# RWKV block: decay in PSUM beside k, scans of 256 columns with the initial value as operand, six state buffers instead of five

**Trace summary.** How to read it: one execution, slowest core, us unless ns; L and a number is a source line. 1 busy time by engine, 2 the same in 40 slices (tenths; PEclk the granted TensorE clock), 3 DMA queues, 4 the chain that set the end, 5 groups by cost and what they waited for, 6 DMA issues and landing times. The chain is left out here.

```text
span 300.5 us, 3148 instructions; the slowest of 8 cores (295.6 to 300.5 us)
## 1 busy us (share of the span) xinstructions
PE 219.2 (73%) x1052; PEld 136.7 (46%) x1052; DVE 220.9 (74%) x277; ACT 73.4 (24%) x198; POOL 155.0 (52%) x121
## 2 busy tenths in 40 slices
PE   5696791924951958487975496197489799889995
PEld 1365671601740535255743262064246547434854
DVE  1662715999399999999079799979999998346512
ACT  1350331302363112011221121012422212105311
POOL 3363750556453769859735297329838366511100
PEclk9699598775695768677988579669958959999999
DMA  7996025554020565510055445484651400000101
GB/s 188 288 323 232 2 61 132 134 171 188 1 70 0 120 167 126 124 43 2 28 131 123 105 108 126 131 230 127 184 151 40 128 9 0 35 0 0 37 4 66
DMA packets 9439, 31.07 MB, mean 103 GB/s; under 512 B 1168, under 2 KB 2832, under 8 KB 8400
## 3 DMA queue, kind: packets, MB, share of 16 engines
q1 hardware_dynamic: 8704, 26.58, 32.5%
q10 hardware_dynamic: 720, 4.30, 4.7%
HBM read 11.94 MB, written 1.05 MB: 43 GB/s over the span
## 5 line engine op out<-in xcount | busy, mean ns | idle before, releaser
L805 DVE TENSOR_TENSOR_SCAN state<-pw,state 128x514 f32<-128x514 f32 x64 | 100.5, 1610 | 19.9 <-ACT state L642 16.6
L931 POOL TENSOR_TENSOR state<-state,pr 128x1024 f32<-128x1024 f32 x32 | 74.4, 2327 | 15.0 <-DVE state L805 13.8
L795 DVE TENSOR_TENSOR state<-state,ps_k 128x1024 f32<-128x1024 f32 x32 | 38.6, 1207 | 7.1 <-DMA state<-v_first 5.5
L936 POOL TENSOR_TENSOR head_rs<-head_var,minus_half 128x16 f32<-128x16 f32 x8 | 25.0, 3128 | 27.3 <-ACT head_var L652 27.3
L461 PE MATMUL ps_y<-state,c_later 128*32 128x256 f32 x256 | 27.0, 507 | 15.4 <-POOL state L931 7.7
L928 POOL COPY c_later<-state 128x4 f32<-128x4 f32 x16 | 5.0, 315 | 37.6 <-DVE state L805 37.6
L476 PE MATMUL ps_f<-fin_y,c_later 128*128 128x256 f32 x16 | 7.6, 570 | 21.3 <-DVE fin_y L824 21.3
L358 PE MATMUL ps_a<-mixed_g,W_Wg 128*128 128x256 f32 x64 | 20.0, 471 | 0.0
L413 PE MATMUL ps_d<-t_stack,mix_w 128*128 128x256 f32 x28 | 8.7, 415 | 14.0 <-issue 9.7
L461 PEld LDWEIGHTS ps_y<-state,c_later 128*32 128x32 f32 x256 | 6.0, 125 | 26.3 <-POOL state L931 9.3
L514 PE MATMUL ps_a<-W_fWr,channel 128*128 128x512 f32 x32 | 17.2, 689 | 0.0
(11 more groups left out here) (105 smaller groups left out, 352.3 us busy)
## 6 DMA issues: line engine op xcount, KB each, us to landing
state<-v_first SPq DMA_DIRECT2D x16, 514.0 KB
state<-xxx SPq DMA_DIRECT2D x16, 514.0 KB
x_all<-in_x SPq DMA_DIRECT2D x4, 256.0 KB, 14.6
W_Wv<-in_Wv ACTq DMA_DIRECT2D x1, 1024.0 KB, 10.1
W_Wk<-in_Wk ACTq DMA_DIRECT2D x1, 1024.0 KB, 10.1
W_Wr<-in_Wr ACTq DMA_DIRECT2D x1, 1024.0 KB, 13.7
W_Wg<-in_Wg ACTq DMA_DIRECT2D x1, 1024.0 KB, 16.3
W_Wo<-in_Wo SPq DMA_DIRECT2D x1, 1024.0 KB, 9.8
```

What stands on the lines that cost most here:

```text
L795: nc.vector.tensor_tensor(four[:, :, 1:N + 1], four[:, :, 1:N + 1], ps_k[par][:, 0:N].unsqueeze(1).to_broadcast([P, Q, N]), ALU.mult)\
L805: nc.vector.tensor_tensor_scan(both, pw[:, par, :, :].rearrange("p q t -> p (q t)"), both, 0.0, ALU.mult, ALU.add).then_inc(scan_set, 1)
L931: nc.gpsimd.tensor_tensor(four[:, :, 0:N], four[:, :, 0:N], pr[:, s % 2, :].unsqueeze(1).to_broadcast([P, Q, N]), ALU.mult).then_inc(rs_se ...
L936: nc.gpsimd.tensor_tensor(head_rs[:, :, :], head_var[:, :, :], minus_half[:, :].rearrange("p (t h) -> p t h", t=TILES), ALU.pow)\
```

**Starting point.**

| | before |
|---|---|
| time, median of 3 runs | 303.77 us |
| the profiled execution's own time | 302.27 us |
| its span, slowest core | 300.5 us |
| VectorE busy | 220.9 us (74%) |
| TensorE busy (matmuls) | 219.2 us (73%) |
| GpSimd busy | 155.0 us (52%) |
| ScalarE busy | 73.4 us (24%) |
| VectorE busy, 75 to 125 us | 43.2 of 50 us |
| VectorE busy, 125 to 155 us | 20.2 of 30 us |
| VectorE busy, 155 to 200 us | 40.6 of 45 us |
| VectorE busy, 200 to 240 us | 38.6 of 40 us |
| VectorE busy, 260 to 300 us | 15.5 of 40 us |
| TensorE busy, 260 to 300 us | 36.0 of 40 us |
| granted TensorE clock, mean, slowest core | 0.818 |

**Task.**

```python
w = time_decay + jnp.tanh(xw @ decay_w1) @ decay_w2
w = jnp.exp(-jnp.exp(w)).reshape(B, L, H, S)
...
def step(s, inp):
    k_l, v_l, w_l, r_l = inp
    a = k_l[..., :, None] * v_l[..., None, :]
    out = jnp.einsum('bhs,bhst->bht', r_l, faaaa * a + s)
    s_new = a + w_l[..., None] * s
    return (s_new, out)
...
y = ((y - gm) * jax.lax.rsqrt(gv + EPS)).reshape(B, L, C) * gn_w + gn_b
x = x + y * g @ Wo.T
xc = _ln(x, ln2_w, ln2_b)
...
rr = jax.nn.sigmoid(xr2 @ fWr.T)
kk = jnp.square(jax.nn.relu(xk2 @ fWk.T))
x = x + rr * (kk @ fWv.T)
```

**Patch.** The decay is written by ScalarE, in a step of its own (`fade`), into columns 256 to 511 of the PSUM bank in which k stands in columns 0 to 255; `pw` and its zeroed columns are gone. Each slot runs four scans of 256 columns, one per sequence, which read the decay from PSUM and take the initial value as a scalar operand straight from `s0`. ScalarE still writes column 0 of `state`, but now only GpSimd's `read` waits for it. The product with k waits for the decay as well, and the k projection of a group waits for all scans of the group two before. `state` has six buffers.

```diff
@@ -34,7 +34,7 @@
 HG = P // HEAD
 Q = 4
 SLOTS = HEAD // Q
-BUFS = 5
+BUFS = 6
 LORA = 32
 QUARTERS = P // LORA
 DECAY = 64
@@ -68,32 +68,32 @@
-        ("mix", 0, "g", 1), ("split_w", 2), ("project", 0, 0, "k"), ("shift", 1, 2), ("slot", 0, 0, 0),
+        ("mix", 0, "g", 1), ("split_w", 2), ("project", 0, 0, "k"), ("fade", 0, 0), ("shift", 1, 2), ("slot", 0, 0, 0),
...
-        ("slot", 0, 0, 3), ("reduce", 0, 0), ("project", 0, 1, "k"), ("read", 0, 0, 2), ("read", 0, 0, 3),
+        ("slot", 0, 0, 3), ("reduce", 0, 0), ("project", 0, 1, "k"), ("fade", 0, 1), ("read", 0, 0, 2), ("read", 0, 0, 3),
...
-        ("slot", 0, 2, 3), ("project", 0, 3, "k"), ("reduce", 2, 1), ("read", 0, 2, 3), ("project", 0, 3, "w"),
+        ("slot", 0, 2, 3), ("project", 0, 3, "k"), ("reduce", 2, 1), ("read", 0, 2, 3), ("project", 0, 3, "w"), ("fade", 0, 3),
...
-        ("project", 1, 0, "w"), ("diagonal", 3), ("slot", 0, 3, 3), ("project", 1, 1, "w"), ("reduce", 3, 1),
+        ("project", 1, 0, "w"), ("fade", 1, 0), ("diagonal", 3), ("slot", 0, 3, 3), ("project", 1, 1, "w"), ("reduce", 3, 1),
...
-        ("slot", 1, 0, 0), ("read", 0, 3, 2), ("project", 1, 1, "k"), ("spread", 2), ("read", 0, 3, 3), ("gated", 2),
+        ("slot", 1, 0, 0), ("read", 0, 3, 2), ("project", 1, 1, "k"), ("fade", 1, 1), ("spread", 2), ("read", 0, 3, 3), ("gated", 2),
...
@@ -185,7 +185,6 @@
         pr, v_rows = (sb(n, [P, 2, N]) for n in ("pr", "v_rows"))
         v_all = [sb("v_first", [P, Q, N + 1]), xxx]
         e_w = sb("e_w", [P, 2, N])
-        pw = sb("pw", [P, 2, 2, N + 1])
         gate = sb("gate", [P, HALVES, G, N])
 
 
@@ -432,7 +431,7 @@
                 at = slice(P * g, P * g + P)
                 if kind == "k":
                     dst, done = ps_k[s % 2], k_full
-                    wait(pe, kv_set, SLOTS * (s - 1))
+                    wait(pe, scan_set, Q * SLOTS * (s - 1))
                     wait(pe, diag_set, s - 1)
                 else:
                     read = {"v": v_set, "w": e_set, "r": r_set, "g": gate_set}[kind]
@@ -623,14 +622,14 @@
                 elif kind == "w":
                     wait(act, w_set, s - 1)
                     nc.scalar.activation(e_w[:, par, :], src, ACT.Exp, bias=vec("time_decay", g)).then_inc(e_set, 1)
-                    act.wait_ge(e_set, s + 1)
-                    wait(act, scan_set, 2 * SLOTS * (s - 1))
-                    if s < 2:
-                        act.wait_ge(consts_set, 4)
-                    nc.scalar.activation(pw[:, par, :, 1:N + 1], e_w[:, par, :].unsqueeze(1).to_broadcast([P, 2, N]),
-                                         ACT.Exp, scale=-1.0).then_inc(w_set, 1)
                 else:
                     nc.scalar.activation(gate[:, b, g, :], src, ACT.Tanh, scale=0.5).then_inc(th_set, 1)
+
+            def fade(b, g):
+                s, par = G * b + g, (G * b + g) % 2
+                act.wait_ge(e_set, s + 1)
+                act.wait_ge(k_full, s + 1)
+                nc.scalar.activation(ps_k[par][:, N:2 * N], e_w[:, par, :], ACT.Exp, scale=-1.0).then_inc(w_set, 1)
 
             def slot(b, g, i):
                 n = SLOTS * (G * b + g) + i
@@ -680,14 +679,14 @@
                 nc.scalar.activation(all_f, all_f, ACT.Square).then_inc(kk_set, 1)
 
             act.dma_start(small["first"][:], dram["first"]).then_inc(small_in["first"], 16)
-            act.wait_ge(consts_set, 4)
+            act.wait_ge(consts_set, 3)
             nc.scalar.activation(unread[:, :], eps[:, :], ACT.Exp)
             for n in BIG[:1]:
                 act.dma_start(W[n][:, :, :], dram[n]).then_inc(big_in[n], 16)
             act.wait_ge(small_in["first"], 16)
             steps = {"turn": turn, "low_rank": low_rank, "split_w": split_w, "split_t": split_t, "decay": decay,
-                     "project": project, "slot": slot, "centre": centre, "variance": variance, "spread": spread,
-                     "gated": gated, "receptance": receptance,
+                     "project": project, "fade": fade, "slot": slot, "centre": centre, "variance": variance,
+                     "spread": spread, "gated": gated, "receptance": receptance,
                      "key": key}
             for stage, *at in order:
                 if stage in steps:
@@ -791,23 +790,21 @@
                 par, four = s % 2, state[:, n % BUFS]
                 dve.wait_ge(v_in[n % BUFS], 16 * (n // BUFS + 1))
                 if i == 0:
-                    dve.wait_ge(k_full, s + 1)
+                    dve.wait_ge(w_set, s + 1)
                 nc.vector.tensor_tensor(four[:, :, 1:N + 1], four[:, :, 1:N + 1],
                                         ps_k[par][:, 0:N].unsqueeze(1).to_broadcast([P, Q, N]), ALU.mult)\
                     .then_inc(kv_set, 1)
-                if i == 0:
-                    dve.wait_ge(w_set, s + 1)
-                dve.wait_ge(first_set, n + 1)
+                if b:
+                    dve.wait_ge(carry_set, SLOTS * g + i + 1)
                 dve.wait_ge(kv_set, n + 1)
-                for e in range(2):
-
-                    both = four[:, 2 * e:2 * e + 2, :].rearrange("p q t -> p (q t)")
-                    nc.vector.tensor_tensor_scan(both, pw[:, par, :, :].rearrange("p q t -> p (q t)"), both, 0.0,
-                                                 ALU.mult, ALU.add).then_inc(scan_set, 1)
+                for q in range(Q):
+                    column = four[:, q, 1:N + 1]
+                    nc.vector.tensor_tensor_scan(column, ps_k[par][:, N:2 * N], column, s0[:, g, i, q:q + 1], ALU.mult, ALU.add)\
+                        .then_inc(scan_set, 1)
 
             def diagonal(s):
                 dve.wait_ge(r_set, s + 1)
-                dve.wait_ge(k_full, s + 1)
+                dve.wait_ge(w_set, s + 1)
                 wait(dve, y_set, s)
                 nc.vector.scalar_tensor_tensor(diag[:, :], pr[:, s % 2, :], vec("faaaa", s % G), ps_k[s % 2][:, 0:N],
                                                ALU.mult, ALU.mult).then_inc(diag_set, 1)
@@ -866,7 +863,6 @@
             nc.vector.memset(eps[:, :], EPS).then_inc(consts_set, 1)
             nc.vector.memset(half[:, :], 0.5).then_inc(consts_set, 1)
             nc.vector.memset(minus_half[:, :], -0.5).then_inc(consts_set, 1)
-            nc.vector.memset(pw[:, :, :, 0], 0.0).then_inc(consts_set, 1)
             steps = {"stats": stats, "norm": norm, "turn": turn, "shift": shift, "low_rank": low_rank, "split_t": split_t,
                      "mix": mix, "project": project, "slot": slot, "diagonal": diagonal, "head_sums": head_sums,
                      "sum_y": sum_y, "spread": spread,
@@ -923,7 +919,8 @@
             def read(b, g, i):
                 s, n = G * b + g, SLOTS * (G * b + g) + i
                 four = state[:, n % BUFS]
-                pool.wait_ge(scan_set, 2 * n + 2)
+                pool.wait_ge(first_set, n + 1)
+                pool.wait_ge(scan_set, Q * n + Q)
                 if b == 0:
                     nc.gpsimd.tensor_copy(s0[:, g, i, :], four[:, :, N]).then_inc(carry_set, 1)
                 if i == 0:
@@ -956,7 +953,7 @@
             pool.wait_ge(small_in["first"], 16)
             for n in (1, 2):
                 nc.gpsimd.tensor_copy(ln[n][:, :, 0], states[:, n - 1, :]).then_inc(ln_edge[n], 1)
-            pool.wait_ge(consts_set, 4)
+            pool.wait_ge(consts_set, 3)
             steps = {"stats": stats, "shift": shift, "split_w": split_w, "mix": mix, "read": read, "variance": variance,
                      "gated": gated, "value": value}
             for stage, *at in order:
```

More of the change, by code:

```diff
@@ L78, in schedule @@
         ("read", 0, 1, 1), ("reduce", 1, 0), ("split_w", 4), ("slot", 0, 1, 2), ("split_t", 1), ("slot", 0, 1, 3),
-        ("read", 0, 1, 2), ("read", 0, 1, 3), ("project", 0, 2, "k"), ("project", 0, 0, "g"), ("project", 0, 1, "g"),
+        ("read", 0, 1, 2), ("read", 0, 1, 3), ("project", 0, 2, "k"), ("fade", 0, 2), ("project", 0, 0, "g"), ("project", 0, 1, "g"),
         ("mix", 1, "w", 0), ("spread", 0), ("gated", 0), ("reduce", 1, 1), ("mix", 1, "w", 1), ("reduce", 1, 2),
@@ L95, in schedule @@
         ("sum_y", 3), ("diagonal", 4), ("centre", 3), ("variance", 3), ("slot", 1, 0, 3), ("reduce", 4, 0),
-        ("project", 1, 2, "w"), ("reduce", 4, 1), ("slot", 1, 1, 0), ("read", 1, 0, 2), ("project", 1, 2, "k"),
+        ("project", 1, 2, "w"), ("reduce", 4, 1), ("slot", 1, 1, 0), ("read", 1, 0, 2), ("project", 1, 2, "k"), ("fade", 1, 2),
         ("spread", 3), ("read", 1, 0, 3), ("gated", 3), ("mix", 1, "g", 0), ("read", 1, 1, 0), ("mix", 1, "g", 1),
@@ L106, in schedule @@
         ("turn", 2, 1), ("blend", "fmaa_k", 0), ("reduce", 6, 0), ("slot", 1, 2, 3), ("diagonal", 6),
-        ("variance", 5), ("read", 1, 2, 2), ("load", 3), ("receptance", 0), ("project", 1, 3, "k"), ("spread", 5),
+        ("variance", 5), ("read", 1, 2, 2), ("load", 3), ("receptance", 0), ("project", 1, 3, "k"), ("fade", 1, 3), ("spread", 5),
```

**Predicted.** VectorE was taken to set the pace between about 47 and 251 us. From 303.8 us: 15 off for scans, 3 for the wait, 1 for the buffer, plus 1 and 2 of costs, giving 288 us, range 279 to 297.

**Outcome.** Faster: a run takes 7.1% less time than it did.

The changed kernel took 282.65 us (median of 4, 281.06 to 283.84) against 303.67 us before (also a median of 4, one run more than in the table of before): a ratio of 0.9288, 95% interval 0.9241 to 0.9335. That is 21.0 us less. The ratios in this document leave disturbed executions out, the medians don't, so the two can differ by up to about half a per cent. The profiled execution took 281.06 us, with a span of 279.1 us.

A forecast was written before the change was run, and what follows sets the result against it.

The forecast's parts named there:

- The main cause: VectorE's scans: GpSimd slows VectorE when both inputs lie in SBUF, so one scan input moves to PSUM.
- The saving in the scans: VectorE's scans: four short ones at 2.76 us replace a mean pair at 3.22 us, saving 15 us over 32 slots.
- hoped-for 20 us: VectorE's scans: overlap of successive short operations, up to 0.1 us, would bring the 15 us saving towards 20 us.
- The wait for the first column: VectorE's 16.6 us of waits for ScalarE's first column vanish; 3 us counted, most passing to the wait for the decay.
- The sixth buffer: State buffers: a sixth helps the few waits for the repeated v, 1 to 2 us; 1 us in the sum.
- The costs: About 1 us for TensorE's later k projection and first products; 2 us of VectorE's saving absorbed by TensorE and GpSimd.
- The last stretch: End of the kernel: the last 50 us are TensorE's and keep their length.
- The way to the other side: Short scans at about 1.0 us, 25 us more of VectorE, 322 us in all; slower by over 2% given 0.05.

**Why the prediction was right, and which of its terms were mis-sized.**

**The main cause.** One of the two scan inputs left SBUF, and with it GpSimd's hold on VectorE. Put back alone (decay in SBUF, all else as changed), it cost 26 us: 308.95 us against 282.65. The scans' busy sum then rose from 85.6 to 115.4 us at an unchanged median (726 and 723 ns). With the decay still in SBUF but most of GpSimd's product left out, the sum fell back to 87.1 us. The forecast had read this from two facts of the profile before: scans with a mean of 1610 ns at a median of 1229, stretched beside GpSimd's operations, and a product on the same tile with one input in PSUM that never left 1.19 to 1.22 us. Both readings held.

The 21 us come from three parts. The short scans with neither the decay in PSUM nor the saved wait are a loss: 315.05 us, 3.3% over the kernel before. Moving the decay to PSUM then took off 23 us (to 292.05 us, 3.2% under the kernel before), and dropping VectorE's wait for ScalarE's column, which the initial value as operand makes possible, another 9.4 us (to 282.65). So short scans and PSUM together bring some 10 us net, and the dropped wait brings about as much. The sizes are rough, since the kernels ran on different chips and occasions, and the first of them had five buffers.

The stretching looks like one engine standing until the other's instruction ends. In the kernel before, two scans took 4.60 us together from 120.22 us on, and the second began at 122.8. GpSimd's product ended at 119.59 + 2.17 = 121.76 us, 1.54 us after the first scan began; 1.54 + 1.2 for a scan alone is 2.7 us, near the measured 2.6 (122.8 - 120.22). GpSimd's next operation began at 121.72 and took 2.01 us instead of the 1.09 it needs undisturbed: it stood until the first scan was done, and then the second scan stood for it. In the changed kernel the shift into `sx`, with both inputs in SBUF, still took 2.31 us beside GpSimd's product instead of 0.69. The Trainium skill, page "SBUF — State Buffer", section "Who interferes with whom", says that VectorE and GpSimd share a port pair as an exclusive lock, that a VectorE instruction with two SBUF inputs contends with a GpSimd instruction that reads SBUF, and one with at most one SBUF input, outside the two-port modes, doesn't. By that rule, leaving aside the one column of initial values that a short scan also reads from SBUF, all short scans of the changed kernel should run undisturbed; this case's trace agrees (723 to 753 ns for all 128).

**The saving in the scans** came out as forecast, 15 us against 14.9 us measured (100.5 - 85.6), but partly by luck, since two errors cancelled. The forecast set the four short scans of a slot at 4 x 0.69 = 2.76 us and the old pair at 2 x 1.61 = 3.22 us. A single short scan is dearer, 0.73 us, but the starts of successive ones overlap, so four hold VectorE for 85.6 / 32 = 2.67 us. The old pair overlapped in the same way and held it for 100.5 / 32 = 3.14 us. Each side was thus some 0.08 us too high, and the difference stayed right. The forecast counted the overlap only for the short scans, which is why its hoped-for 20 us didn't come. Against an undisturbed long pair (2.35 us) the short form costs 0.32 us more a slot, 10 us in 32 slots. By itself it is a loss: with decay in SBUF, the wait kept and five buffers the kernel took 3.3% longer than the kernel before (interval 2.1 to 4.6%).

**The wait for the first column** was the term that was mis-sized most. The forecast gave 3 of its 16.6 us to the end of the kernel, and took the rest for order and late inputs that the wait for the decay would take over. With the wait alone put back, the kernel took 292.05 us, 9.4 us more (nearer 12 us by the ratios), and in the changed kernel the profile shows no wait of VectorE for the decay. The forecast's reason was half right: those waits were indeed order, but ScalarE's own. The write of 0.19 us stood in its list behind copies that waited for TensorE's projections (9.82 us at the border of the halves in the kernel with the wait), and none of these is needed by the scans now. Another wait took over mainly at that border, and it was not the decay's: 7.21 us for the v of the second half.

**The sixth buffer** was given 1 to 2 us. With five buffers the changed kernel took 281.73 us, so no gain can be seen (ratios to the kernel before 0.9252 with five, 0.9184 to 0.9319, and 0.9288 with six, 0.9241 to 0.9335). VectorE's waits for v are the same with both, 13.7 to 17.4 us and 13.5 to 17.1 us over the eight cores.

**The costs**, about 1 us for later k and first products and 2 us that TensorE and GpSimd would absorb, can only be estimated together: 303.7 - 14.9 - 9.4 = 279.4 us, and 282.65 us were measured, so some 3 us of the two savings didn't reach the end, 6 us if the wait is put at 12. No run shows which of the two costs they are. The last stretch kept its length as forecast, 50.2 us after the last scan's start against 49.5. VectorE's idle time did not grow to swallow what the scans saved, it fell by 6.8 us. The forecast of 288 us was 5 us too high: it gave the wait 6 us too little, and the sixth buffer 1 us that it didn't bring. The time lies in its range of 279 to 297. The way to the other side, short scans of 1.0 us through the PSUM input with a scalar initial value, did not occur: the scan took 726 ns with PSUM and 723 ns with SBUF.

What isn't settled: the effect of the moved `fade` step and of the later k projection was not isolated, and a long scan with its decay in PSUM was not tried: its two copies of 257 columns don't fit beside the 256 of k in the tile of 512. So what PSUM alone would bring to the kernel before, without the short form's cost, is open.

**What to carry to other kernels.**

Where VectorE and GpSimd work side by side, compare the mean of each two-input VectorE group with its median. A mean far above the median beside GpSimd operations is worth a trial of moving one input to PSUM: here the move was worth 23 to 26 us, of which the cutting of the operation into shorter pieces took back about 10 us. A tiny write in another engine's ordered list costs what stands before it there, so a value that an instruction can take as an operand should not travel through that list.

**What the runs showed of the hardware.**

- The contention runs both ways. When the decay alone went back to SBUF, GpSimd's product over `state` rose from a mean of 2202 to 2271 ns, and its `head_rs` group from 2914 to 3056 ns a piece; in the kernel before they took 2327 and 3128 ns.
- Shorter scans with two inputs in SBUF are stretched no less. Mean less median, times the count, gives 64 x (1610 - 1229) = 24 us for the long scans and 128 x (961 - 723) = 30 us for the short ones with decay in SBUF, single ones up to 2730 ns.
- A scan of 514 columns took 1229 ns, one of 256 took 726 ns: 503 ns for 258 columns, 1.95 ns a column, and about 0.23 us fixed. This estimate takes both forms for alike, though only the short one has its initial value as an operand from SBUF. The fixed part is more than the 0.15 us read from the elementwise operations.
